# Softmax divisors applied behind the value product, probabilities turned in two row tiles, and TensorE's rows without a loop

**Profile.** One profiled execution on the slowest core, in us unless ns is written; L12 is line 12 of the kernel. 1 busy time (PEld: TensorE's weight loads), 2 busy tenths in 40 slices (PEclk: granted clock), 3 DMA queues, 4 the chain that ended last, 5 costly groups with the idle time before them and its releaser, 6 DMA issues.

```text
span 4408.6 us, 138629 instructions
## 1 busy us (share of the span) xinstructions
PE 4292.2 (97%) x52160; PEld 3384.1 (77%) x52160; DVE 2390.8 (54%) x4057; ACT 2669.9 (61%) x7799; POOL 1792.9 (41%) x1165
## 2 busy tenths in 40 slices
PE   7999999999999999999999998899999999999998
PEld 5676666666666666666666666799999999999997
DVE  4666666666666666666666666333333333333333
ACT  4776776677777677677767776344444444444443
POOL 3555555555455554555545554101222222222221
PEclk9999999999999999999999999999999999999999
DMA  5455555555555455555555554501022022021000
GB/s 161 135 140 130 138 138 131 138 133 138 136 134 142 130 138 136 134 134 137 138 130 138 137 133 115 176 0 76 0 114 114 0 114 100 14 114 75 39 38 39
DMA packets 737160, 485.98 MB, mean 110 GB/s; under 512 B 548842, under 2 KB 682730, under 8 KB 733036
## 3 DMA queue, kind: packets, MB, share of 16 engines
q1 hardware_dynamic: 736748, 479.46, 38.7%
HBM read 310.79 MB, written 168.57 MB: 109 GB/s over the span
## 4 chain that ended last, share of the span: by engine, by line
PE 96%; issue 2%; DVE 1%; ACT 0%; POOL 0%; SPq 0%; DMA 0%; ACTq 0%; DVEq 0%; POOLq 0%
PE ps L774 18%; PE ps L765 18%; PE ps L492 15%; PE ps L572 12%; PE ps L562 9%; PE ps L590 7%; PE ps L513 5%; PE ps L538 3%; PE ps L542 3%; PE ps L441 3%; PE ps L446 2%; PE ps L453 1%; ACT arena L861 0%; POOL arena L1254 0%; SPq L299 0%
## 5 line engine op out<-in xcount | busy, mean ns | idle before, releaser
L861 ACT ACTIVATE arena<-ps,arena 128x196 f32<-128x196 f32 x2048 | 841.4, 423 | 778.2 <-PE ps L572 583.2
L1254 POOL TENSOR_TENSOR arena<-arena 128x784 f32<-128x784 f32 x512 | 764.3, 1493 | 1261.4 <-DVE arena L1010 1258.4
L929 ACT ACTIVATE arena<-ps,gate_bias 128x128 f32<-128x128 f32 x1824 | 571.0, 364 | 863.6 <-PE ps L774 863.6
L774 PEld LDWEIGHTS ps<-arena 128*128 128x128 f32 x7296 | 862.3, 192 | 18.1 <-DVE arena L1157 1.8
L774 PE MATMUL ps<-arena 128*128 128x128 f32 x7296 | 863.8, 275 | 1.9 <-DVE arena L1157 1.6
L765 PE MATMUL ps<-arena 128*128 128x256 f32 x3648 | 839.6, 380 | 3.9 <-issue 3.9
L1004 DVE TENSOR_REDUCE arena<-ps 128x4 f32<-128x784 f32 x512 | 499.1, 975 | 483.4 <-PE ps L562 478.2
L765 PEld LDWEIGHTS ps<-arena 128*128 128x128 f32 x3648 | 671.4, 191 | 83.4 <-issue 4.3
L492 PE MATMUL ps<-arena 128*128 128x512 f32 x1536 | 724.5, 601 | 2.0 <-DVE arena L978 1.4
L851 ACT ACTIVATE arena<-arena 32x512 f32<-32x512 f32 x512 | 582.4, 1138 | 9.4
L1149 DVE TENSOR_TENSOR arena<-arena 128x256 f32<-128x256 f32 x304 | 129.3, 425 | 835.9 <-ACT arena L929 835.9
(11 more groups left out here) (70 smaller groups left out, 4230.3 us busy)
## 6 DMA issues: line engine op xcount, KB each, us to landing
arena<-v_scratch SPq DMA_DIRECT2D x1024, 98.0 KB
arena<-in_x SPq DMA_DIRECT2D x128, 512.0 KB, 4.1
arena<-k_scratch SPq DMA_DIRECT2D x256, 225.5 KB, 3.8
arena<-tn_scratch SPq DMA_DIRECT2D x9, 4096.0 KB, 21.4
k_scratch<-arena SPq DMA_DIRECT2D x64, 512.0 KB, 3.8
v_scratch<-arena SPq DMA_DIRECT2D x64, 512.0 KB, 5.1
t_scratch<-arena SPq DMA_DIRECT2D x256, 128.0 KB, 4.1
tn_scratch<-arena SPq DMA_DIRECT2D x256, 128.0 KB, 3.4
```

The lines of the kernel that those rows point to most:

```text
L774: last = mm(ps[:, 3 * (r // 2 % 2) + k, lo:lo + COLS], w_h[:, k, kt, P * m:P * m + P], prev[:, kt, :], start=False, stop=(m == G - 1 and k ...
L861: last = copy(probs[u % BUFS][:, s, :], ps[:, S_BANK + s // 2, 256 * (s % 2):256 * (s % 2) + KEYS], ACT.Exp, bias=nmx[u % BUFS][:, s:s + 1 ...
L929: last = nc.scalar.activation(gate[k][:, COLS * m:COLS * m + COLS], ps[:, 3 * (r // 2 % 2) + k, COLS * (G * (r % 2) + m):COLS * (G * (r % ...
L1254: nc.gpsimd.tensor_tensor(probs[u % BUFS], probs[u % BUFS], rc[u % BUFS].unsqueeze(2).to_broadcast([P, HPG, KEYS]), ALU.mult)\
```

**Old kernel.**

| what | value |
|---|---|
| time, median of 3 runs | 4412.88 us (4400.94 to 4414.98) |
| profiled execution: its own time, its span | 4410.34 us, 4408.6 us |
| granted TensorE clock, mean | 0.993 of full speed |
| PE busy | 4292.2 us (97%), 52160 matmuls |
| PEld busy (weight loads, beside PE) | 3384.1 us (77%) |
| DVE busy | 2390.8 us (54%) |
| ACT busy | 2669.9 us (61%) |
| POOL busy | 1792.9 us (41%) |
| chain that ended last | PE 96%, issue 2%, DVE 1% |

**Computes.**

```python
q = jnp.einsum('bchw,oc->bohw', x, wq)              # x: normalised over the channels
kv = jnp.einsum('bchw,oc->bohw', x, wkv)            # windows of 14x14 per block of 8x8
attn = jnp.einsum('bnqd,bnkd->bnqk', q * SCALE, k) + _pos_bias(q, height_rel, width_rel)
attn = jnp.where(mask[None, :, None, :], jnp.finfo(attn.dtype).min, attn)
attn = jax.nn.softmax(attn, axis=-1)
out = jnp.einsum('bnqk,bnkd->bnqd', attn, v)
...
out = jnp.einsum('bchw,oc->bohw', out, w_out) + b_out[None, :, None, None]
...
x = x + out
t = t + ffn(layernorm(t))                           # an LSTM-like recurrence over 4096 tokens
```

**Change tried.** GpSimd's division of the probabilities is gone. VectorE writes each inverse sum 32 times, so that rc holds 128 columns (head, dimension); TensorE transposes that (spread_sums, called ahead of the scores in every slot) into the second half of the bank of the weighted values; ScalarE copies it out for a duo (keep_wide), and keep_result multiplies by it where it only copied. The transposes of the probabilities work on 64 partitions each, par 0 and par 1 in turn, into two banks, and both banks are reported ready at the end of all sixteen. In ScalarE's order keep_wide stands behind keep_turned, and in slots 2 and 6 behind one copy of keys or queries; in VectorE's order keep_result moves behind invert_sums. TensorE's rows are written out 64 times in place of the loop; the other engines keep theirs.

```diff
-        p_t = [carve(2, HPG, P) for _ in range(2)]
+        p_t = [carve(2, 2, HPG, Q) for _ in range(2)]
...
-        rc = [carve(HPG) for _ in range(BUFS)]
+        rc = [carve(HPG * D) for _ in range(BUFS)]
+        wide = carve(G * P)
...
             def turn_probs(n, u):
-                pe.wait_ge(pn_ready, count(n, UNITS, u + 1))
+                wait_alone(pe, p_ready, count(n, UNITS, u + 1))
+                await_alone(pe, pt0_evac, count(n, UNITS, u))
+                await_alone(pe, pt1_evac, count(n, UNITS, u))
                 for kh in range(2):
-                    await_(pe, (pt0_evac, pt1_evac)[kh], count(n, UNITS, u))
                     for s in range(HPG):
-                        last = nc.tensor.transpose(ps[0:KH, PT_BANK + kh, P * s:P * s + P],
-                                                   probs[u % BUFS][:, s, KH * kh:KH * kh + KH], ident)
-                    last.then_inc(pt_ready, 1)
+                        for par in range(2):
+                            rows = slice(Q * par, Q * par + Q)
+                            lo = Q * (HPG * kh + s)
+                            last = nc.tensor.transpose(ps[0:KH, PT_BANK + par, lo:lo + Q],
+                                                       probs[u % BUFS][rows, s, KH * kh:KH * kh + KH], ident[rows, rows])
+                            if kh == 1 and s == HPG - 1:
+                                last.then_inc(pt_ready, 1)
+            def spread_sums(n, u):
+                duo, g = divmod(u, G)
+                pe.wait_ge(rc_ready, count(n, UNITS, u + 1))
+                if g == 0:
+                    await_(pe, o_evac, count(n, DUOS, duo))
+                nc.tensor.transpose(ps[:, O_BANK, G * P + P * g:G * P + P * g + P], rc[u % BUFS], ident).then_inc(rc_wide, 1)
...
-                                      p_t[u % 2][0:KH, kh, slot, Q * par:Q * par + Q],
+                                      p_t[u % 2][0:KH, par, kh, slot, :],
...
+            def spread_next(n, u):
+                if u >= 2:
+                    spread_sums(n, u - 2)
+                elif exists(row(n, -1)):
+                    spread_sums(row(n, -1), u + UNITS - 2)
...
                     relate(after, 0)
+                spread_next(n, 0)
                 scores(n, 0)
                 weigh_next(n, 0)
...
-            def chain_rows():
-                for n in range(4):
-                    first_part((0, n))
-                    last_part((0, n))
-                first_part((0, 4))
-                with pe.Fori(2, ROWS // 2 - 2) as half:
-                    for n in range(2):
-                        last_part((half, n))
-                        first_part((half, n + 1))
-                for n in range(3):
-                    last_part((ROWS // 2 - 2, n))
-                    first_part((ROWS // 2 - 2, n + 1))
-                last_part((ROWS // 2 - 2, 3))
...
-            chain_rows()
+            for n in range(ROWS):
+                first_part((0, n))
+                last_part((0, n))
             end, past, late = (0, ROWS - 1), (0, ROWS - 2), (0, ROWS - 3)
             turn_probs(end, UNITS - 2)
             spread2(late)
+            spread_sums(end, UNITS - 2)
             weigh_values(end, UNITS - 2)
             mean2(past)
...
-                copy(p_t[u % 2][0:KH, 0].rearrange("p l q -> p (l q)"), ps[0:KH, PT_BANK, :], ACT.Copy).then_inc(pt0_evac, 1)
+                copy(p_t[u % 2][0:KH, 0].rearrange("p h l q -> p (h l q)"), ps[0:KH, PT_BANK, :], ACT.Copy).then_inc(pt0_evac, 1)
+            def keep_wide(n, duo):
+                await_(act, o_evac, count(n, DUOS, duo))
+                act.wait_ge(rc_wide, count(n, UNITS, G * duo + G))
+                act.wait_ge(o_ready, count(n, UNITS, G * duo + G))
+                copy(wide, ps[:, O_BANK, G * P:2 * G * P], ACT.Copy).then_inc(wide_kept, 1)
...
+                    if u in (0, 2) and exists(before):
+                        keep_wide(before, 2 + u // 2)
+                    if u in (4, 6):
+                        keep_wide(n, (u - 4) // 2)
...
                 dve.wait_ge(p_ready, count(n, UNITS, u + 1))
-                await_(dve, pn_ready, count(n, UNITS, u - 3))
-                nc.vector.reciprocal(rc[u % BUFS], sums_p[u % BUFS]).then_inc(rc_ready, 1)
+                await_(dve, rc_wide, count(n, UNITS, u - 3))
+                nc.vector.reciprocal(rc[u % BUFS].rearrange("p (a h d) -> p h a d", h=2, d=D),
+                                     sums_p[u % BUFS].rearrange("p (h a) -> p h a", h=2).unsqueeze(3)
+                                     .to_broadcast([P, 2, HPG // 2, D])).then_inc(rc_ready, 1)
...
-                cp(p_t[u % 2][0:KH, 1].rearrange("p l q -> p (l q)"), ps[0:KH, PT_BANK + 1, :]).then_inc(pt1_evac, 1)
+                cp(p_t[u % 2][0:KH, 1].rearrange("p h l q -> p (h l q)"), ps[0:KH, PT_BANK + 1, :]).then_inc(pt1_evac, 1)
             def keep_result(n, duo):
                 await_(dve, y_ready, count(n, 2, -2))
+                dve.wait_ge(wide_kept, count(n, DUOS, duo + 1))
                 dve.wait_ge(o_ready, count(n, UNITS, G * duo + G))
-                cp(o_b[n[1] % 2][:, :, P * duo:P * duo + P], ps[:, O_BANK, 0:G * P].rearrange("p (g q) -> p g q", g=G))\
-                    .then_inc(o_evac, 1)
+                tt(o_b[n[1] % 2][:, :, P * duo:P * duo + P], ps[:, O_BANK, 0:G * P].rearrange("p (g q) -> p g q", g=G),
+                   wide.rearrange("p (g q) -> p g q", g=G), ALU.mult).then_inc(o_evac, 1)
...
-                        if exists(before):
-                            keep_result(before, 2)
...
-                    if u == 2 and exists(before):
-                        keep_result(before, 3)
-                    if u in (4, 6):
-                        keep_result(n, (u - 4) // 2)
...
+                    if u in (0, 2) and exists(before):
+                        keep_result(before, 2 + u // 2)
+                    if u in (4, 6):
+                        keep_result(n, (u - 4) // 2)
...
-            def divide_probs(n, u):
-                pool.wait_ge(rc_ready, count(n, UNITS, u + 1))
-                nc.gpsimd.tensor_tensor(probs[u % BUFS], probs[u % BUFS],
-                                        rc[u % BUFS].unsqueeze(2).to_broadcast([P, HPG, KEYS]), ALU.mult)\
-                    .then_inc(pn_ready, 1)
...
-                    if u >= 1:
-                        divide_probs(n, u - 1)
-                    elif exists(before):
-                        divide_probs(before, UNITS - 1)
...
```

More of the change, by code:

```diff
@@ L190, in metaformer @@
         s_ready, mx_ready, p_ready = sem("s_ready"), sem("mx_ready"), sem("p_ready")
-        rc_ready, pn_ready = sem("rc_ready"), sem("pn_ready")
+        rc_ready, rc_wide, wide_kept = sem("rc_ready"), sem("rc_wide"), sem("wide_kept")
         pt_ready, pt0_evac, pt1_evac = sem("pt_ready"), sem("pt0_evac"), sem("pt1_evac")
@@ L635, in first_part @@
                     keys(ahead, 0)
+                spread_next(n, 1)
                 scores(n, 1)
@@ L642, in first_part @@
                     values(ahead, 0)
+                spread_next(n, 2)
                 scores(n, 2)
@@ L650, in first_part @@
                     values(ahead, 1)
+                spread_next(n, 3)
                 scores(n, 3)
@@ L656, in first_part @@
                     relate(after, 1)
+                spread_next(n, 4)
                 scores(n, 4)
@@ L666, in first_part @@
                     output(before, 0)
+                spread_next(n, 5)
                 scores(n, 5)
@@ L675, in last_part @@
                 before, far = row(n, -1), row(n, 3)
+                spread_next(n, 6)
                 scores(n, 6)
@@ L683, in last_part @@
                     output(before, 1)
+                spread_next(n, 7)
                 scores(n, 7)
@@ L738, in _ @@
             turn_probs(end, UNITS - 1)
+            spread_sums(end, UNITS - 1)
             weigh_values(end, UNITS - 1)
@@ L915, in _ @@
             end = (0, ROWS - 1)
-            for u in range(2):
-                keep_turned(end, UNITS - 2 + u)
+            keep_turned(end, UNITS - 2)
+            keep_wide(end, DUOS - 2)
+            keep_turned(end, UNITS - 1)
+            keep_wide(end, DUOS - 1)
             act.wait_ge(consts, 16 * 10)
@@ L1101, in _ @@
             residual(past, 1)
+            keep_turned(end, UNITS - 2)
             keep_result(end, 2)
-            keep_turned(end, UNITS - 2)
             invert_sums(end, UNITS - 1)
@@ L1294, in _ @@
             sum2((0, ROWS - 2))
-            divide_probs((0, ROWS - 1), UNITS - 1)
             square2((0, ROWS - 2))
```

**After the run.** Slower: a run takes 4.8% more time than it did.

| | before | after |
|---|---|---|
| time, median | 4412.88 us (5 runs) | 4619.88 us (5 runs) |
| ratio, 95% interval | | 1.0475 (1.0455 to 1.0496) |
| profiled execution: own time, span | 4410.34, 4408.6 us | 4619.88, 4618.1 us |
| first matmul of the recurrence (its V products) | 2790.3 us | 2999.4 us |
| TensorE idle before one group, the largest | 55.4 us (scores) | 212.6 us (the new transpose) |

The kernel is 207 us slower, and all of it lies in the attention rows: the recurrence starts 209 us later and is as long as before. TensorE's busy time hardly changed (4292.2 to 4306.9 us); its idle time grew by 195 us.

A forecast was written before the change was run, and what follows sets the result against it. TensorE was taken to bound the band rows; per row, 1.75 us of waits less 1.0 (turn) and 0.72 (loop) came to about zero, and shading of 0.25 us per row, 16 us, gave 4429 us, range 4340 to 4510.

The forecast's parts named there:

- shorter turn: TensorE's transposes of the probabilities, as two row tiles: gain 0.2 us per unit in five units of eight, 1.0 per row.
- moved divisors: Inverse sums transposed on TensorE instead of GpSimd's division: even-unit waits 1.75 us per row, added transpose about 0.12 each.
- the shading: Allowance on the whole sum toward the slow side: 0.25 us per row, 16 us in 64 rows.
- TensorE bounds the rows; GpSimd's divisions pay nothing.: Band rows: TensorE runs without waiting for data, so removing GpSimd's divisions gains nothing by itself.
- The waits in even slots cost 1.75 us per row.: New transpose ahead of scores awaits the bank: units 0, 2, 4, 6 late by 0.6, 0.3, 0.84, 0 us.
- The turn falls from 0.92 to 0.55 us, one change of shape costs 0.05.: TensorE's probability transposes: overlapping 64-column row tiles take 0.55 us, not 0.92; one more tile-shape change costs perhaps 0.05.
- The added transpose costs 0.12 us.: TensorE's new transpose of the inverse sums, a full 128 columns: about 0.12 us, counted against the turn's gain.
- The loop costs 0.72 us per row.: TensorE's loop branch costs 33.8 us in 47 rows; writing the rows out gains 0.72 us per row.

**Why the prediction was wrong.**

I forecast 4429 us (4340 to 4510), slower by 16 us, with 0.48 for slower and 0.34 for faster; the time was 4619.88 us, 207 us above the kernel before. The side was the likelier one, the size was far off.

**The main cause.** The new transpose of the inverse sums stands ahead of the scores in TensorE's order and, in every even slot, waits until the last pair of units has left its PSUM bank; that needs maxima, exponentials, two ScalarE copies and a VectorE product, and the inversion with 32 copies of each sum makes VectorE late in that chain. TensorE waited 209.3 us for it, and the kernel lost 207; that the two agree is a net, as the shorter turn gave time back and the added transposes and a lower clock took it (TensorE's busy time rose by 15 us). With the inversion narrow alone the kernel took 4550.7 us, with the sums turned behind the scores alone 4544.84, with both 4449.4: together they are worth 170 us.

**Where the 191 us went that the forecast was short.** Two terms failed, by about as much each. The moved divisors were put at 150 us (112 of waits, 38 of transposes); from 4363.0 us, with row tiles and written-out rows but GpSimd's division, to 4619.88 they cost 257. The shorter turn was put at a gain of 102 us and gave none. The loop, the shading and the faster runs of before in the experiments take some 18 us off again.

**"TensorE bounds the rows; GpSimd's divisions pay nothing."** Right for the kernel before, whose TensorE had no such waits. Only after the turn had become shorter did GpSimd's division show: 53.5 us of TensorE waiting, with row tiles and rows written out and the division kept, against 4.1 with whole-height turns.

**"The waits in even slots cost 1.75 us per row."** The mechanism was right and the size was half of it: 209.3 us in 64 rows are 3.27 us. The step that failed is that the inversion was left out of the sum. I read VectorE's product from the row of the copy it replaces, and took the inversion for as short as it was. It went from 178 to 953 ns, and ahead of slot 0 it stands twice in the path: ahead of the maxima in slot 7, and ahead of the product in slot 0. With it narrow the wait was 135.2 us, 2.1 us per row, close to the estimate. By slots too: with it narrow slots 0, 2, 4 and 6 waited 0.55, 0.40, 0.90 and 0 us, where the estimate had the scores late by 0.6, 0.3, 0.84 and 0; with it wide they waited 0.98, 1.18, 0.90 and 0. From 4 to 128 columns the inversion grows by (953 - 178) / 124, 6.25 ns per column. The new product of 256 columns takes 393 ns, 1.5 ns per column. The Trainium skill, "VectorE: DVE Perf Modes", in the walkthrough of the 8-slice pipeline, says that a reciprocal is an iterative divide, with a repeat count of 8; the trace fits that in so far as the inversion costs four times as much per column as the product.

**"The turn falls from 0.92 to 0.55 us, one change of shape costs 0.05."** The 0.92 us hold ahead of statistics and projections (1509.27 to 1510.19 us in the kernel before); in the place that the forecast read, 1514.28 us, the next piece starts after 1.01. The turn took 0.58 us from start to start; as its columns add up to as many as before, the two row tiles overlap. The 0.05 had no source: two statistics matmuls of 512 columns behind the turn took 0.97 us instead of 0.86, so 0.1 us goes back. The Trainium skill, "TensorEngine Tiling (Array Packing)", under Key Properties, says that changing the tiling mode drains the engine; the trace agrees as far as these 0.1 us. The net 0.24 us per unit should have been worth 123 us in 512 units. This is the second step that failed, as the turn's gain was worth nothing: with rows written out the kernel took 4362.59 us with whole-height turns and 4363.0 with row tiles.

**What the sum lacked: the clock.** I took TensorE at full clock throughout, as it was in the rows of before (granted clock 1.00). With row tiles, four 512-column matmuls behind the statistics took 3.66 us instead of 1.96, at 1.2 instead of 2.4 GHz, and such stretches came in about every second row (24 in 2000 us). Summed over 2000 us, the granted clock lacked 59.7 us with row tiles and rows written out, 3.4 us with rows written out alone. Over some 2,700 us of rows that is about 76 us, and with 49 us more of waiting for GpSimd it makes up for the 123. The two profiled executions (4364.27 and 4382.43 us) show the same: TensorE's busy time fell by only 45 us and its idle time rose by 63. What makes the clock fall was not isolated and stays open. What the traces show is where: of 158 falls in eight kernels 129 came with the sixteen one-column matmuls of the statistics, and the other 29 at a gap in TensorE's work of 1.4 us or more.

**"The added transpose costs 0.12 us."** From its start to that of the scores it is 0.20 us (1505.34 to 1505.54), 102 us in 512 units instead of 61. Placed between scores and values, as in the kernel with both edits, it is 0.25 us (1505.62 to 1505.87 there), 128 us in 512 units. With order and inversion mended the kernel took 4449.4 us, 86 us more than with row tiles and written-out rows but GpSimd's division. Between the profiled executions (4447.0 and 4382.43 us) it is 65 us: 128 for the transposes, less 50 of waiting and about 28 of half clock (39.2 instead of 59.7 us lacking in 2000), leave 50, and 15 us stay untraced.

**"The loop costs 0.72 us per row."** Right: rows written out alone gained 42 us (0.72 us in each of 56 looped rows is 40). With row tiles the same step was worth 115 us, as the loop then cost gaps at two places and the clock fell at many of them: 23 of that kernel's 33 falls in 2000 us.

In sum, from 4404.79 us: the loop gives 42, the row tiles nothing, and the moved divisors cost 257 (4363.0 to 4619.88), of which order and inversion are 170. Each step was measured with those named before it in place. How the changed kernel would do with whole-height turns was not run.

**What to carry to other kernels.**

In an order that is written out, look for what each new wait stands in front of: an operation two units behind that waits for a bank, placed ahead of the operation that feeds three other engines, stops the whole chain. Price the new form of an operation by its kind and width, not by the row it replaces, and ask what stands behind it in its engine's queue. And where TensorE is the bound, shorter matmul work is not time saved until the granted clock of that stretch is read again.

**What the runs showed of the hardware.**

- An inversion on VectorE costs 178 ns for 4 columns and 953 ns for 128.
- Two row tiles of 64 partitions overlap: sixteen transposes of 64 columns took 0.58 us, eight of 128 columns, as many columns in all, 0.92 us.
- TensorE fell to 1.2 GHz for about 3.5 us in a row while the profile shows it busy throughout, behind sixteen one-column matmuls. In the kernel before the same sixteen left the clock at 2.4 GHz in all but 2 of some 47 rows. With fewer waits it fell more often: 13 stretches in 2000 us in the changed kernel, 36 with the sums turned behind the scores. With row tiles and written-out rows 38 rows had a wait for GpSimd just before the statistics; the clock fell in 21 of them and held in 17.
- The hardware loop on TensorE cost 33.8 us in 47 rows before; with more, smaller transposes in its body it cost 80 us in 2000 us, in two gaps per pass, and 23 falls of the clock stood at these gaps. Written out with whole-height turns, 64 rows of code ran with hardly a gap ahead of the scores (0.6 us); the changed kernel kept 16.3 us of unexplained gaps ahead of the relative terms and 7.8 ahead of the scores.
